# Self-attention with block-diagonal values, a ones column per head, and the mask added by TensorE

**Profiler page.** The page is one execution under the profiler, slowest core; times in us unless marked ns, Lnnn a source line. Parts: engine busy times, 40 slices in busy tenths (PEclk is TensorE's granted clock), DMA queues, the critical chain, the costliest instruction groups (busy, mean ns, idle before and its releaser), DMA issues.

```text
span 1377.6 us, 28270 instructions
## 1 busy us (share of the span) xinstructions
PE 1246.1 (90%) x11012; PEld 713.2 (52%) x11118; DVE 860.5 (62%) x2029; ACT 563.0 (41%) x1143; POOL 382.8 (28%) x328
## 2 busy tenths in 40 slices
PE   6878899999999999999988869999898997698998
PEld 2346677788544444444445544444444455464553
DVE  6869899999532233001757774868985566665751
ACT  4447798999532222230224234232321333141520
POOL 3001100000133331323132110333412089994300
PEclk9989899999999999999999989999999997689999
DMA  7214453221154325864405220433545212331001
GB/s 228 72 54 124 112 164 109 86 61 39 21 134 122 91 61 101 243 176 88 111 8 118 48 47 1 107 92 78 152 100 123 61 18 82 93 90 31 0 24 39
DMA packets 126147, 120.85 MB, mean 88 GB/s; under 512 B 67144, under 2 KB 84040, under 8 KB 126024
## 3 DMA queue, kind: packets, MB, share of 16 engines
q1 hardware_dynamic: 101512, 87.32, 22.3%
q0 software_dynamic: 18816, 23.07, 9.5%
q10 hardware_dynamic: 5696, 8.76, 2.0%
HBM read 121.22 MB, written 2.10 MB: 90 GB/s over the span
## 4 chain that ended last, share of the span: by engine, by line
PE 69%; DVE 22%; issue 4%; ACT 3%; DMA 1%; POOL 0%; DVEq 0%; POOLq 0%; ACTq 0%
PE psum L692 43%; PE psum L1044 8%; PE psum L1338 4%; PE psum L701 3%; PE psum L930 3%; DVE stats L2114 2%; DVE big L2330 2%; PE psum L1056 2%; DVE big L2324 1%; PE psum L707 1%; DMA ybuf<-in_ctx_dram 1%; PE psum L905 1%; DVE big L2082 1%; PE psum L923 1%; PE psum L1326 1%
## 5 line engine op out<-in xcount | busy, mean ns | idle before, releaser
L692 PE MATMUL psum<-y_mem,ring_hi 128*128 128x512 bf16 x866 | 266.3, 387 | 10.9 <-DVE y_mem L2052 4.1
L692 PE MATMUL psum<-ring_hi,y_mem 128*128 128x512 bf16 x553 | 169.1, 392 | 8.3 <-DVE ring_lo L2660 3.3
L692 PE MATMUL psum<-y_mem,ring_lo 128*128 128x512 bf16 x441 | 170.5, 387 | 0.3
L3116 POOL TENSOR_TENSOR ring_lo<-stage,ring_hi 128x512 bf16<-128x512 f32 x96 | 111.8, 1188 | 145.1 <-DMA ring_hi<-in_L_xattn_Wff_dram 75.5
L692 PEld LDWEIGHTS psum<-y_mem,ring_hi 128*128 (+1 forms) x896 | 87.6, 99 | 112.8 <-issue 10.6
L692 PE MATMUL psum<-ring_lo,y_mem 128*128 128x512 bf16 x346 | 116.8, 389 | 7.9 <-DVE y_mem L2568 6.4
L1457 ACT ACTIVATE big<-psum 100x512 bf16<-100x512 f32 (+3 forms) x208 | 109.9, 560 | 28.2 <-PE psum L701 19.6
L3111 POOL DMA_DIRECT2D ring_hi<-in_L_xattn_Wff_dram x12 | 9.6, 799 | 352.5 <-DVE big L2349 312.6
L692 PEld LDWEIGHTS psum<-ring_hi,y_mem 128*128 128x128 bf16 x576 | 57.8, 101 | 82.4 <-issue 20.1
L2438 DVE TENSOR_TENSOR side<-psum,ybuf 128x512 f32<-128x512 f32 x32 | 22.1, 692 | 118.6 <-ACT ybuf L1702 118.6
L2330 DVE TENSOR_TENSOR big<-psum,big 100x512 bf16<-100x512 f32 x128 | 87.2, 682 | 9.1 <-ACT big L1457 8.6
(11 more groups left out here) (277 smaller groups left out, 2697.8 us busy)
## 6 DMA issues: line engine op xcount, KB each, us to landing
big<-in_ctx_dram SPq DMA_DIRECT2D x64, 200.0 KB
stage<-in_L_xattn_Wff_dram SPq DMA_DIRECT2D x12, 1024.0 KB, 5.4
ybuf<-in_ctx_dram SPq DMA_DIRECT2D x50, 200.0 KB
ring_hi<-in_L_xattn_Wff_dram POOLq DMA_DIRECT2D x12, 512.0 KB, 7.4
ybuf<-in_L_ffn_W_fc_dram ACTq DMA_DIRECT2D x16, 256.0 KB, 3.5
ybuf<-in_L_ffn_W_proj_dram ACTq DMA_DIRECT2D x16, 256.0 KB, 3.4
stage<-in_L_ffn_W_fc_dram SPq DMA_DIRECT2D x4, 1024.0 KB, 5.4
stage<-in_L_ffn_W_proj_dram SPq DMA_DIRECT2D x4, 1024.0 KB, 5.1
```

What stands on the lines that cost most here:

```text
L692: ins = pe.matmul(bank, l, r, start=n == 0, stop=n == len(passes) - 1)
L3116: ins = pool.tensor_tensor(lo[:, k], src[:, k], hi[:, k], ALU.subtract)
```

**Starting point.**

- median of 3 runs: 1379.87 us (1376.7 to 1382.7)
- the profiled execution: 1379.55 us, span 1377.6 us
- mean granted TensorE clock: 0.952
- busy, share of the span: TensorE 1246.1 us (90%), VectorE 860.5 (62%), ScalarE 563.0 (41%), GpSimd 382.8 (28%)
- chain that ended last: TensorE 69%, VectorE 22%, issue 4%, ScalarE 3%

**Computes.**

```python
# first block (L0): causal
scores = jnp.einsum('bhqd,bhkd->bhqk', q, k) * scale
mask = jnp.triu(jnp.full((t, t), NEG, jnp.float32), k=1)
attn = jax.nn.softmax(scores + mask, axis=-1)
out = jnp.einsum('bhqk,bhkd->bhqd', attn, v)
return out @ wo + bo

# second block (L1): no mask
attn = jax.nn.softmax(jnp.einsum('bhnld,bhnmd->bhnlm', qb, kb), axis=-1)
out = jnp.einsum('bhnlm,bhnmd->bhnld', attn, vb)
```

**Modification.**

- The value tile of a head pair `(m = 0, 1)` becomes block-diagonal: for 128 rows of keys (64 of each `m`) there are columns for both heads, zero where row and head do not belong together. The high part gets a 33rd column per head that is one. One product of 128 rows replaces two of 64 rows, and its column `AD` is the softmax sum.
- VectorE no longer sums the probabilities. It takes the reciprocal of the sums from the PSUM bank after the product.
- In the first block the causal mask is brought into each score bank by one matmul with the identity, ahead of the score products, which accumulate on it. VectorE treats both blocks alike: a maximum over the bank and four subtractions.
- GpSimd writes the zeros and ones, for both halves, once for each block. The buffers grow to hold them, and `key_no` and `ones` are shrunk or moved.

```diff
@@ scores (TensorE)
+                    if n == 0:
+                        pe.matmul(bank[:, 0:4 * S].rearrange("p (m s) -> p m s", m=4), identb[:],
+                                  causal[:].unsqueeze(1).to_broadcast([P, 4, S]), start=True, stop=False)
                     for o, m, b2 in parts:
...
-                        pe.matmul(o, q[0], k[0], start=True, stop=False)
+                        pe.matmul(o, q[0], k[0], start=n == 1, stop=False)
                         pe.matmul(o, q[0], k[1], start=False, stop=False)
-                        ins = pe.matmul(o, q[1], k[0], start=False, stop=True)
+                        ins = pe.matmul(o, q[1], k[0], start=False, stop=n == 1 or m == 3)
@@ soft (TensorE)
-                    for m in range(2):
-                        key = "o", n, h, u, m
-                        bank = open_bank(key, h)[:, 0:256].rearrange("p (j r d) -> p j r d", j=2, r=4)
-                        rows_ = slice(64 * m, 64 * m + 64)
-                        for j in range(2):
-                            for r in range(4):
-                                for b2 in range(2):
-                                    ins = product(bank[64 * b2:64 * b2 + 64, j, r],
-                                                  [(cut(pT, lambda y: y[rows_, u % 2, 4 * j + r, b2 * S:(b2 + 1) * S]),
-                                                    cut(vb[h], lambda y: y[rows_, 2 * u + b2, 4 * j + r, :]))])
+                    if u == 0:
+                        pe.wait_ge(v_filled, 6 * (2 * n + h + 1))
+                    for j in range(2):
+                        key = "o", n, h, u, j
+                        bank = open_bank(key, h)[:, 0:8 * (AD + 1)].rearrange("p (r m e) -> p r m e", r=4, m=2)
+                        for r in range(4):
+                            for b2 in range(2):
+                                o = bank[64 * b2:64 * b2 + 64, r]
+                                (ph, pl), (vh, vl) = (cut(pT, lambda y: y[:, u % 2, 4 * j + r, b2 * S:(b2 + 1) * S]),
+                                                      cut(vb[h], lambda y: y[:, 2 * u + b2, 4 * j + r]))
+                                pe.matmul(o, ph, vh, start=True, stop=False)
+                                pe.matmul(o[:, :, 0:AD], ph, vl, start=False, stop=False)
+                                ins = pe.matmul(o, pl, vh, start=False, stop=True)
                         ins.then_inc(ready_of(key), 1)
@@ weigh (VectorE)
-                if n == 0:
-                    for r in range(4):
-                        key = "s", n, h, u, r
-                        produced(dve, key)
-                        dve.tensor_tensor(prob[:, u % 2, r], raw[:, r], causal[:].unsqueeze(1).to_broadcast([P, 4, S]), ALU.add)\
-                            .then_inc(freed_of(key), 1)
-                    for r in range(4):
-                        evacuated(dve, ("s", n, h, u, r))
-                    flat = prob[:, u % 2].rearrange("p r m s -> p (r m) s")
-                    c.link(dve.tensor_reduce(s_max[:, u % 2], flat, AX.X, ALU.max))
-                    dve.tensor_tensor(flat, flat, s_max[:, u % 2].unsqueeze(2).to_broadcast([P, AH, S]), ALU.subtract).then_inc(p_max, 1)
-                    return
@@ soft (VectorE)
-                    dve.wait_ge(p_exp, (2 * n + h) * HT + u + 1)
-                    c.link(dve.reduce_sum(s_sum[:, u % 2], prob[:, u % 2].rearrange("p r m s -> p (r m) s"), AX.X))
-                    c.link(dve.reciprocal(s_sum[:, u % 2], s_sum[:, u % 2]))
...
-                    for m in range(2):
-                        key = "o", n, h, u, m
-                        dve.tensor_tensor(obuf[:, u % 2].rearrange("p (j m r d) -> p j m r d", j=2, m=2, r=4)[:, :, m],
-                                          produced(dve, key)[:, 0:256].rearrange("p (j r d) -> p j r d", j=2, r=4),
-                                          s_sum[:, u % 2].rearrange("p (r j m) -> p m j r", r=4, j=2)[:, m].unsqueeze(3)
-                                          .to_broadcast([P, 2, 4, AD]), ALU.mult).then_inc(freed_of(key), 1)
+                    banks = [produced(dve, ("o", n, h, u, j))[:, 0:8 * (AD + 1)].rearrange("p (r m e) -> p r m e", r=4, m=2) for j in range(2)]
+                    inverse = s_sum[:, u % 2].rearrange("p (j r m) -> p j r m", j=2, r=4)
+                    for j in range(2):
+                        ins = dve.reciprocal(inverse[:, j], banks[j][:, :, :, AD])
+                    c.link(ins)
+                    for j in range(2):
+                        dve.tensor_tensor(obuf[:, u % 2].rearrange("p (j m r d) -> p j r m d", j=2, m=2, r=4)[:, j], banks[j][:, :, :, 0:AD],
+                                          inverse[:, j].unsqueeze(3).to_broadcast([P, 4, 2, AD]), ALU.mult)\
+                            .then_inc(freed_of(("o", n, h, u, j)), 1)
@@ GpSimd
+            def value_blocks(h):
+                for m in range(2):
+                    rows_ = slice(64 * m, 64 * m + 64)
+                    fill(vb[h][0][rows_, :, :, 1 - m], 0.0)
+                    fill(vb[h][0][rows_, :, :, m, AD:AD + 1], 1.0)
+                    fill(vb[h][1][rows_, :, :, 1 - m], 0.0)
...
                 if e == W["mixn", "v"]:
+                    pool.wait_ge(block_used, 6)
+                    for h in range(2):
+                        value_blocks(h)
                     for h in range(2):
                         shift_rows(bo, ("bias", 0), "a0", h)
...
                 if e == W["fc", 0]:
+                    for h in range(2):
+                        evacuated(pool, ("y", "a1", h, HT - 1))
+                        value_blocks(h)
                     shift_rows(bo, ("bias", 1), "a1", 0)
```

More of the change, by code:

```diff
@@ L47 @@
 ACT_CREDIT = 2
-CONSTS = 12
+CONSTS = 11
 SC_E = 20
@@ L53 @@
 KB = 256
+HALF = 32 * KB + KB // 4
 FULL_TILES = (SCTX + P - 1) // P
@@ L151, in build @@
         o_mem = sb("o_mem", [P, 32 * KB])
-        big = sb("big", [P, 64 * KB])
+        big = sb("big", [P, 2 * HALF])
         side = sb("side", [P, 8 * KB])
@@ L159, in build @@
         identb = sb("identb", [P, P], BF16)
-        ones = sb("ones", [P, P])
+        ones = sb("ones", [P, 1])
         causal = sb("causal", [P, S], BF16)
@@ L166, in build @@
         small = sb("small", [P, 168])
-        key_no = sb("key_no", [P, S], I32)
         flag = sb("flag", [P, 1], I32)
@@ L203, in home @@
         def home(at_kb, kb, dt, pattern, **dims):
-            return [carve(big, 32 * h + at_kb, kb, dt, pattern, **dims) for h in range(2)]
+            return [carve(big, h * HALF / KB + at_kb, kb, dt, pattern, **dims) for h in range(2)]
         def home_halves(at_kb, kb, pattern, **dims):
-            return [halves(big, 32 * h + at_kb, kb, pattern, **dims) for h in range(2)]
+            return [halves(big, h * HALF / KB + at_kb, kb, pattern, **dims) for h in range(2)]
         ym = [halves(y_mem, 8 * h, 4, "p (k n) -> p k n", k=KC) for h in range(2)]
@@ L212, in build @@
         kh = home_halves(8, 4, "p (k n) -> p k n", k=KC)
-        vb = home_halves(16, 4, "p (b g e) -> p b g e", b=8, g=8)
+        vb = [[x, y] for x, y in zip(home(16, 8.25, BF16, "p (b g m e) -> p b g m e", b=8, g=8, m=2),
+                                     home(24.25, 8, BF16, "p (b g m e) -> p b g m e", b=8, g=8, m=2))]
         prob = carve(o_mem, 0, 8, F32, "p (i r m s) -> p i r m s", i=2, r=4, m=4)
@@ L222, in build @@
         gated = home(0, 4, F32, "p (i n) -> p i n", i=2)
-        mixT = [[halves(big, 32 * h + 8.125 + 8 * i, 4, "p (k n) -> p k n", k=KC) for i in range(2)] for h in range(2)]
+        mixT = [[halves(big, h * HALF / KB + 8.125 + 8 * i, 4, "p (k n) -> p k n", k=KC) for i in range(2)] for h in range(2)]
         kact = [mixT[h][0] for h in range(2)]
@@ L240, in build @@
         rel_id = carve(side, 2.625, 1 / 32, F32)
+        key_no = carve(side, 2.75, 0.25, I32)
         sc = [carve(side, 3 + 0.5 * h, 7 / 16, F32, "p (n t) -> p n t", t=HT) for h in range(2)]
@@ L293, in build @@
         block_used = sem("block_used")
-        p_max, p_exp, bv_ready, x_mixed = map(sem, ("p_max", "p_exp", "bv_ready", "x_mixed"))
+        p_exp, bv_ready, x_mixed, v_filled, keys_numbered = map(sem, ("p_exp", "bv_ready", "x_mixed", "v_filled", "keys_numbered"))
         om_ready, mix_a, mix_b, mix_hi, mix_lo = map(sem, ("om_ready", "mix_a", "mix_b", "mix_hi", "mix_lo"))
@@ L737, in _ @@
                     pe.wait_ge(flag_part, 1)
-                    pe.matmul(FLAG, ones[0:B, :], small[0:B, 152:153], start=True, stop=True).then_inc(XN["shared_ready"], 1)
+                    pe.matmul(FLAG, ones[0:B, 0:1].to_broadcast([B, P]), small[0:B, 152:153], start=True, stop=True).then_inc(XN["shared_ready"], 1)
                 if 3 <= n < 7:
@@ L1160, in turn_o @@
                 bank = open_bank(key, h, True)
-                for m in range(2):
-                    evacuated(pe, ("o", n, h, u, m))
+                for j in range(2):
+                    evacuated(pe, ("o", n, h, u, j))
```

(35 more changed lines are left out.)

**Outcome.** New time over old: 1.0036, so close to no change.

The changed kernel is slightly slower: ratio 1.0036 of its time to the time before, 95% interval 1.0023 to 1.005. It was forecast at 1366 us: 14 us faster than the 1379.87 us of the three runs known then, 10 us faster than the median of all twenty.

What follows compares the result with a forecast made beforehand. TensorE, mostly busy in both self-attention blocks, pauses for chains on VectorE and ScalarE. VectorE's 17 us less about 3 us gives 14 us, TensorE about even, perhaps 1 us ahead: 1366 us, between 1355 and 1376.

Steps and rivals of the forecast that it cites:

- the last fills: GpSimd, second set of fills: may delay its next work by 2 or 3 us, but that work has slack.
- VectorE's chain: Both self-attention blocks: subtractions and sums gone from the chain save 17 us, less about 3 us for new reciprocals: 14 us.
- about 1 us from TensorE: TensorE, both attentions: value products save 5 us, mask matmuls cost 3.4 us; about even, perhaps 1 us ahead.
- The mask term: First block's eight tiles: subtraction gone from VectorE, 7 x 1.24 us; mask matmuls add 3.4 us on TensorE.
- The value products: TensorE, sixteen tiles: 48 wider products replace 96 small ones, 1.3 us instead of 1.61 a tile, 5 us saved.
- The sum and the reciprocals: VectorE, sixteen tiles: 1.14 + 0.26 us gone, crossed about six times; two small reciprocals cost 0.4 us together.
- The rival named beforehand: TensorE: value products lose overlap, mask products don't overlap scores; adds 25 us against 14, 1388 us; chance of slower 0.06.

**Why the prediction was wrong.**

**The step that failed.** The prediction said that the last fills might delay GpSimd's next work by 2 or 3 us, "but that work has slack". The next work is a chain of 150 us on GpSimd that makes the ternary weights of the last stage, one block after another, and TensorE needs its last block at once when it leaves the second attention. In the kernel before, the block was ready only 4 us ahead of TensorE. The 8.4 us of fills start when the last tile of the second half is free, right ahead of that chain, and put it back by 7.9 us against TensorE. The faster attention brought TensorE to the block a further 10 us earlier. So TensorE, 15.3 us ahead at the end of the second attention, waited 12.3 us for the block. Vector steps stretched by 2.9 us and products slowed by 2.4 us at a lower clock did the rest, and it was behind.

**The main cause is shown, not argued.** With the product that needs the last block moved behind seven others, the changed kernel took 1371.1 us instead of 1381.2; the same move left the kernel before at 1377.1 us against 1375.9 (ratio 1.001, 0.9989 to 1.0031). With only the fills added to the kernel before, it took 1385.0 us, 9 us more. A third run is weaker evidence. With half of the second block's fills moved from GpSimd to VectorE the wait was 0.3 us and the kernel took 1377.1 us, but only 5.4 us of that are the chain's earlier end; TensorE also came 10.0 us later, 6.4 us of it from the start of the second attention, where the fills now held up VectorE. By the numbers above, a gain ahead of a fixed chain or a delay of that chain alone would each have cost part of the forecast; here both met.

**The size of the attention's gain.** Forecast: 14 us from VectorE's chain (seven subtractions of 1.24 us and six sums with reciprocals of 1.40 us, less 3 us for the new reciprocals) and about 1 us from TensorE. With the wait out of the way the change is worth 6.0 us (1371.1 against 1377.1), so this sum was also too large by more than half. From the start of the first attention to the end of the second (between two copies on ScalarE that all kernels have), three profiles without the change take 544.0, 540.6 and 547.6 us, two with it 533.3 and 533.8: 10.5 us less. Some of it is given back behind the attention: in the kernel with the late product moved, 1.8 us in the vector steps and 1.9 us in the first 49 products behind them. The stretch of the first attention alone (851.19 - 699.79 us in the kernel before, to the same copy on ScalarE in the others) takes 151.4, 152.6 and 152.7 us in three profiles without the change and 148.7, 148.8 and 148.3 us in three with it: about 3.6 us less, where the forecast had seven subtractions alone at 8.7 us. The forecast also started from the median of three runs, 1379.87 us, 3.75 us above that of twenty; that is not the step that failed.

- The mask. The prediction let the removed subtraction save 7 x 1.24 us and charged 0.43 us a tile for four mask matmuls, from the pace of long matmuls. The chain of the kernel before crosses the subtraction six times, not seven, for 8.9 us together, so the saving on VectorE was sized well; the price was not. Measured, a tile's scores went from 1.60 to 2.85 us, 1.25 us more, as much as the subtraction had cost. Four masks of 256 columns between runs of 32-row products do not flow at the pace of 512-column ones: from the start of one mask to the next are 0.70 us, against 0.40 us a bank without them (a quarter of 1.60), and the mask's own 256 columns are 0.11 us of the difference at the long pace. The other 0.2 us stand at the two changes of shape. The kernel before has them too: its last 128-row product starts at 722.81 us and the first 64-row one at 723.12, 0.31 us later, where neighbours of one shape are 0.22 us apart. With the mask back on VectorE and the late product moved, the kernel took 1371.8 us, against 1371.1 with it on TensorE. The mask term, nearly 9 us of the forecast less 3.4, was worth nothing that the runs can resolve. The Trainium skill ("TensorE: Matmul & The Clock Gate", Part 3, The mechanism) says that a weight load overlaps a running matmul only when their row groups differ; a mask of 128 rows shares rows with every score product. Behind the mask the trace agrees: the weights of the first score are loaded only at 728.67 us, when the loader has been idle for 0.32 us. Ahead of it the trace does not: the mask's own weights are loaded at 728.25 us, while a product of 128 rows runs. So the rule as it stands does not explain the gap, and no run separated the load from the rest.

```profile
728.25 0.38 PE L694 MATMUL psum<-y_mem,ring_lo 128*128 128x512 bf16 x1
728.25 0.10 PEld L1153 LDWEIGHTS psum<-causal,identb 128*128 128x128 bf16 x1
728.67 0.11 PEld L1158 LDWEIGHTS psum<-big 32*64 32x64 bf16 x2 [0.32 <-issue]
```

- The value products. Forecast 0.3 us a tile less on TensorE; measured 0.89 us instead of 1.77, three times as much. They were costed one after another at the pace of long products, 27.7 ns for 66 columns (0.215 us for 512), and in the trace 48 of them pass at 18.5 ns each, so that neighbours overlap.
- The sum and the reciprocals. The sums left VectorE as forecast, and the new reciprocals take 0.28 us a tile, where 0.4 were allowed. If the mask is worth nothing, the 6.0 us come from the sums and the value products; no run took these two apart.

**The rival named beforehand** had the value products lose their overlap and the mask products not overlap the scores, at 25 us together. The first did the reverse. The second happened, at 1.25 us a tile on TensorE, and was worth no more than the subtraction it replaced. (The 25 us against a gain of 14 make 1391 us from the 1379.87 that the forecast of 1366 us starts from, not the 1388 us given.) The way in which the time did come out slower, a wait on GpSimd's chain, was not among the ones considered: the delay was named, and dismissed by a slack that had not been measured. The measured 0.4% slower lies within 0.5%, which had been given a chance of 0.12.

**What was read too lightly.** The trace of the kernel before showed GpSimd busy for 58.34 us of the 60 between 1160 and 1220 us, just where part of the gain was to be made. An engine that is never idle there has a date at which it finishes, and a forecast that moves everybody else earlier has to look for who waits on that date. The order of TensorE's program gave it: the shift row, which needs the last ternary weights, stands ahead of the sixteen products that widen the rows for the last stage.

**What to carry to other kernels.**

When a change speeds up one stretch, find the chains on other engines that run beside it without touching it, take the time at which each ends, and compare it with the time at which its consumer now arrives; unless the chain's own start moves too, the slack there is the most the change can gain. Work put on an engine "in its idle time" has to be held against the start of that engine's next long chain, not against its busy share. A consumer of late data may often be placed later in program order for nothing: here one product moved behind seven others turned a loss of 5 us into a gain of 5 us.

**What the runs showed of the hardware.**

- The granted clock fell ahead of the long wait, not because of it. In the changed kernel TensorE was busy for 3.20 us between 1245.0 and 1250.2 us, still at 1.00; from 1250.2 us it had the lower of the two levels (1.2 and 2.4 GHz), and the wait began at 1253.9 us. Behind the wait the mean was 0.79, a mix of the two levels, and 40 products are recorded where the kernel before, at 1.00, did 49. With the late product moved and hardly any wait, the clock was down too, and the first 49 products took 12.60 us, much as behind a wait of 4.2 us (12.63, the kernel before with the fills) and of 11.1 us (12.52, the changed kernel with the mask on VectorE), against 10.74 us at 1.00. Windows of the changed kernel:

```profile
1250.20:1253.90 3.70, 2.63 (x12) 1.74 (x10) 3.67 (x7) 1.97 (x4) 3.70 (x3) 0.50 0.00 0
1253.90:1266.20 12.30, 0.02 (x1) 0.06 (x2) 5.97 (x20) 0.00 (x0) 5.61 (x5) 0.50 0.21 43
1266.20:1277.00 10.80, 10.80 (x40) 4.39 (x41) 0.00 (x0) 0.60 (x1) 0.83 (x1) 0.79 0.01 2
```

of the kernel before:

```profile
1266.50:1277.00 10.50, 10.42 (x49) 4.77 (x49) 5.28 (x22) 1.27 (x3) 2.86 (x3) 1.00 0.01 2
```

and of the changed kernel with the late product moved:

```profile
1252.40:1259.20 6.80, 5.69 (x17) 3.01 (x19) 6.66 (x15) 1.93 (x4) 6.60 (x5) 0.50 0.01 2
```

- Small VectorE operations sometimes stretch while GpSimd works. Operations over 4 elements took 0.17 us in most places, but 0.64, 1.02 and 0.64 us in three places between 1243 and 1247 us of the changed kernel, where GpSimd was busy; in the kernel before, whose GpSimd had ended, none did. With two longer operations over 512 elements, also stretched, that is 2.9 us on the chain. The same steps took 13.3 and 12.3 us in two other profiles in which GpSimd was still at work (the kernel before with the fills, the changed kernel with the late product moved), and 10.5 us with half of the fills on VectorE, where GpSimd had ended at 1254.3 us. The Trainium skill ("GPSIMD Engine Reference", section 8, Key points) says that GpSimd shares its SBUF interfaces with VectorE, with contention when a VectorE instruction has two SBUF inputs or works in a mode of two ports. Two of the three slow ones have two SBUF inputs, the third has one; that the shared interface is the reason was not tested alone.
- A fill of 2048 bf16 zeros took 1.84 us on GpSimd and 0.91 us on VectorE, where it ran as 1024 words of 32 bits; one of 2112 elements in rows of 33 took 1.82 us on VectorE, hardly better than GpSimd's 1.92. The Trainium skill ("VectorE: DVE Perf Modes", Zero memsets can be issued as uint32) describes this form, and the trace agrees.
- Runs of the same instructions differ by several microseconds in one stretch: the first attention with the mask on VectorE took 152.4 us in one profile and 147.1 in another. A difference of 3.6 us between two single profiles was no evidence.
